# Transposes of activations in a gated-delta attention and feed-forward layer: one DMA of 128x1024 each instead of TensorE blocks and eight DMAs of 128x128

### Which function is being tuned?

```python
# attention, per position t (state S, 16 heads of 64)
mixed = silu(causal_conv4(x @ W_qkv.T));  q, k, v = split(mixed);  z = x @ W_z.T
S = S * exp(g_t);  delta = (v_t - S k_t) * beta_t;  S = S + k_t delta;  o_t = S q_t
h = o * silu(z);  h = h * rsqrt(mean(h*h) + eps) * norm_weight
x = layernorm(x + h @ W_out.T)

# feed-forward
def act_quant(x):  scale = 127 / clip(max(abs(x), axis=-1), 1e-5); return round(x*scale) / scale
def weight_quant(w): scale = 1 / clip(mean(abs(w)), 1e-5); return clip(round(w*scale), -1, 1) / scale
def bitlinear(x, w): return act_quant(x) @ weight_quant(w).T
gate = silu(bitlinear(x, w_gate));  up = bitlinear(x, w_up)        # 1024 -> 4096
x = layernorm(x + bitlinear(gate * up, w_down))                    # 4096 -> 1024
```

### What was edited?

In the feed-forward, TensorE's transposes and ScalarE's copies are taken out. SyncE issues one transposing DMA of 128x1024 per tile for x (`sync_xt`) and four per tile for h (`sync_ht`), each straight from SBUF to SBUF. The four for h wait until the down product of the tile before has read `hqfm`, and stand in SyncE's order ahead of the load of the next `x1g`; the one for x stands at the end of the loop's body. In the attention, eight DMAs of 128x128 become one of 128x1024. Semaphore counts follow.

```diff
...
@@ -473,9 +471,7 @@
             e.wait_ge(s_hn, p + 1)
             if p >= 1:
                 wait_filled(e, ("OUT", p - 1, 1))
-            for ic in range(8):
-                e.dma_start(out=hnfm[:, ic * 128:(ic + 1) * 128], in_=hn[:, ic * 128:(ic + 1) * 128],
-                            transpose=True).then_inc(s_hnf, 16)
+            e.dma_start(out=hnfm[:].rearrange("p (i c) -> p i c", i=8), in_=hn[:], transpose=True).then_inc(s_hnf, 16)
         sync_w(e, t, 2)
         if has_tile(t):
             if t >= 2:
@@ -499,20 +495,39 @@
             e.wait_ge(s_pr, t - 2)
         e.dma_start(out=x1g[t % 3][:], in_=x1_d[t * 128:(t + 1) * 128, :]).then_inc(s_x1[t % 3], 16)
 
+    def sync_xt(e, t):
+        e.wait_ge(s_xq, t + 1)
+        if t >= 2:
+            e.wait_ge(s_up, 8 * (t - 1))
+        e.dma_start(out=xqfm[:, (t % 2) * 1024:(t % 2) * 1024 + 1024].rearrange("p (i c) -> p i c", i=8), in_=xq[:],
+                    transpose=True).then_inc(s_xqf, 16)
+
+    def sync_ht(e, t, q):
+        e.wait_ge(s_hq, 4 * t + q + 1)
+        if t >= 1:
+            e.wait_ge(s_dn, t)
+        e.dma_start(out=hqfm[:, q * 1024:(q + 1) * 1024].rearrange("p (i c) -> p i c", i=8),
+                    in_=hq[:, q * 1024:(q + 1) * 1024], transpose=True).then_inc(s_hqf[q], 16)
+
     def sync_ffn(e):
         e.wait_ge(s_x1s[0], 16 * (NTT // 2))
         e.wait_ge(s_x1s[1], 16 * (NTT // 2))
+        sync_x1g(e, 0)
+        wait_codes_stored(e, 2)
+        e.dma_start(out=wd8[:], in_=w8_d[2]).then_inc(s_w8l[2], 16)
+        sync_xt(e, 0)
         for t in range(NTT + 2):
-            if t == 0:
-                sync_x1g(e, 0)
-                wait_codes_stored(e, 2)
-                e.dma_start(out=wd8[:], in_=w8_d[2]).then_inc(s_w8l[2], 16)
+            if 1 <= t <= NTT:
+                for q in range(4):
+                    sync_ht(e, t - 1, q)
             if t + 1 < NTT:
                 sync_x1g(e, t + 1)
             if t >= 2:
                 p = t - 2
                 e.wait_ge(s_po, p + 1)
                 e.dma_start(out=out_d[p * 128:(p + 1) * 128, :], in_=ot[p % 2][:]).then_inc(s_out[p % 2], 16)
+            if t + 1 < NTT:
+                sync_xt(e, t + 1)
         e.wait_ge(s_out[0], 16 * (NTT // 2))
         e.wait_ge(s_out[1], 16 * (NTT // 2))
 
@@ -857,7 +872,7 @@
         if u not in unit_at:
             return
         wait_bank_free(e, u)
-        e.wait_ge(s_hnf, 128 * (tau + 1))
+        e.wait_ge(s_hnf, 16 * (tau + 1))
         if tau == 0:
             e.wait_ge(s_wov, 2)
         for m in range(8):
@@ -1021,30 +1036,6 @@
                 e.wait_ge(s_gc, 2)
             pe_slot(e, t)
 
-    TB = [psolC.bitcast(BF16), pmisc.bitcast(BF16)]
-
-    def pe_xt(e, t):
-        e.wait_ge(s_xq, t + 1)
-        if t >= 1:
-            e.wait_ge(s_hqf, 4 * (t - 1))
-        for ic in range(8):
-            r = e.transpose(TB[0][:, ic * 128:(ic + 1) * 128], in_=xq[:, ic * 128:(ic + 1) * 128], identity=identB[:])
-        r.then_inc(s_xqm, 1)
-
-    def pe_ht(e, t, q):
-        e.wait_ge(s_hq, 4 * t + q + 1)
-        if q >= 2:
-            e.wait_ge(s_hqf, 4 * t + q - 1)
-        elif q == 0:
-            e.wait_ge(s_xqf, min(t + 2, NTT))
-        else:
-            e.wait_ge(s_hqf, 4 * t)
-        for i in range(8):
-            kk = 8 * q + i
-            r = e.transpose(TB[q % 2][:, i * 128:(i + 1) * 128], in_=hq[:, kk * 128:(kk + 1) * 128],
-                            identity=identB[:])
-        r.then_inc(s_hqm, 1)
-
     def pe_gu(e, t, cc):
         n = 8 * t + cc
         xb = (t % 2) * 1024
@@ -1071,7 +1062,7 @@
             e.wait_ge(s_w8l[2], 16)
         for kk in range(32):
             if kk % 8 == 0:
-                e.wait_ge(s_hqf, 4 * t + kk // 8 + 1)
+                e.wait_ge(s_hqf[kk // 8], 16 * (t + 1))
             for oc in range(2):
                 r = e.matmul(psolA if oc == 0 else psolB, lhsT=hqfm[:, kk * 128:(kk + 1) * 128],
                              rhs=wd8[:, kk * 1024 + oc * 512: kk * 1024 + (oc + 1) * 512],
@@ -1081,19 +1072,12 @@
     def pe_ffn(e):
         e.wait_ge(s_w8l[0], 128)
         e.wait_ge(s_w8l[1], 128)
-        pe_xt(e, 0)
         for t in range(NTT):
-            e.wait_ge(s_xqf, t + 1)
+            e.wait_ge(s_xqf, 16 * (t + 1))
             for cc in range(8):
                 pe_gu(e, t, cc)
-                if t >= 1 and cc < 4:
-                    pe_ht(e, t - 1, cc)
-                if t + 1 < NTT and cc == 5:
-                    pe_xt(e, t + 1)
             if t >= 1:
                 pe_down(e, t - 1)
-        for q in range(4):
-            pe_ht(e, NTT - 1, q)
         pe_down(e, NTT - 1)
 
 
@@ -1249,7 +1233,7 @@
         if not has_tile(p):
             return
         e.wait_ge(s_rs, p + 1)
-        e.wait_ge(s_hnf, 128 * p)
+        e.wait_ge(s_hnf, 16 * p)
         e.tensor_tensor(out=heads(hn[:], 16), in0=heads(OW[:], 16),
                         in1=rsm[:].unsqueeze(2).broadcast_to([128, 16, 64]), op=ALU.mult).then_inc(s_hn, 1)
 
@@ -1367,7 +1351,7 @@
         e.tensor_scalar(out=xqy[:], in0=src[:], scalar1=xsc[:, 2:3], scalar2=MAGIC, op0=ALU.mult,
                         op1=ALU.add).then_inc(s_xqy, 1)
         e.wait_ge(s_xqy, t + 1)
-        e.wait_ge(s_xqm, t)
+        e.wait_ge(s_xqf, 16 * t)
         e.tensor_scalar(out=xq[:], in0=xqy[:], scalar1=-MAGIC, scalar2=None, op0=ALU.add).then_inc(s_xq, 1)
 
     def v_h(e, t, cc):
@@ -1393,9 +1377,9 @@
         e.drain()
         e.reciprocal(out=hsc[:, 2:3], in_=hsc[:, 1:2]).then_inc(s_sc, 1)
         e.tensor_mul(out=hsc[:, 4 + t % 2:5 + t % 2], in0=hsc[:, 1:2], in1=srep[:, 2:3])
-        if t >= 1:
-            e.wait_ge(s_hqm, 4 * t)
         for q in range(4):
+            if t >= 1:
+                e.wait_ge(s_hqf[q], 16 * t)
             e.wait_ge(s_ya, 4 * t + q + 1)
             e.tensor_scalar(out=hq[:, q * 1024:(q + 1) * 1024], in0=h2[:, q * 1024:(q + 1) * 1024],
                             scalar1=-MAGIC, scalar2=None, op0=ALU.add).then_inc(s_hq, 1)
@@ -1630,16 +1614,7 @@
         for t in range(T0, TN):
             s_slot(e, t)
 
-    def a_xt(e, t):
-        e.wait_ge(s_xqm, t + 1)
-        e.activation(out=xqfm[:, (t % 2) * 1024:(t % 2) * 1024 + 1024], in_=TB[0], func=AF.Copy).then_inc(s_xqf, 1)
-
-    def a_ht(e, t, q):
-        e.wait_ge(s_hqm, 4 * t + q + 1)
-        e.activation(out=hqfm[:, q * 1024:(q + 1) * 1024], in_=TB[q % 2], func=AF.Copy).then_inc(s_hqf, 1)
-
     def s_ffn(e):
-        a_xt(e, 0)
         for t in range(NTT):
             for cc in range(8):
                 n = 8 * t + cc
@@ -1649,16 +1624,10 @@
                     e.wait_ge(s_h, n - 1)
                 e.activation(out=sil[:, (cc % 2) * 512:(cc % 2) * 512 + 512], in_=psg, func=AF.Silu,
                              scale=xsc[:, 4 + 2 * (t % 2):5 + 2 * (t % 2)]).then_inc(s_sil, 1)
-                if t >= 1 and cc < 4:
-                    a_ht(e, t - 1, cc)
-                if t + 1 < NTT and cc == 5:
-                    a_xt(e, t + 1)
             e.wait_ge(s_sc, t + 1)
             for q in range(4):
                 e.activation(out=h2[:, q * 1024:(q + 1) * 1024], in_=h2[:, q * 1024:(q + 1) * 1024], func=AF.Identity,
                              scale=hsc[:, 2:3], bias=mgc[:, 0:1]).then_inc(s_ya, 1)
-        for q in range(4):
-            a_ht(e, NTT - 1, q)
 
     with es:
         with nc.Block() as blk:
```

More of the change, by code:

```diff
@@ L139, in build_nc @@
     s_xq = sem("v_xq")
-    s_xqm = sem("xq_transposed")
-    s_xqf = sem("xq_copied")
+    s_xqf = sem("xq_transposed")
     s_g = sem("gate_mm")
@@ L149, in build_nc @@
     s_hq = sem("v_hq")
-    s_hqm = sem("hq_transposed")
-    s_hqf = sem("hq_copied")
+    s_hqf = [sem("hq_transposed%d" % i) for i in range(4)]
     s_dn = sem("down_mm")
```

### What does the profiler show before the change?

The page is one execution under the profiler, slowest core; times in us unless marked ns, Lnnn a source line. Parts: engine busy times, 40 slices in busy tenths (PEclk is TensorE's granted clock), DMA queues, the critical chain, the costliest instruction groups (busy, mean ns, idle before and its releaser), DMA issues.

```text
span 2910.3 us, 79607 instructions; the slowest of 8 cores (2894.8 to 2910.3 us)
## 1 busy us (share of the span) xinstructions
PE 2590.0 (89%) x30793; PEld 1532.4 (53%) x30918; DVE 1753.4 (60%) x3058; ACT 1397.6 (48%) x1893; POOL 759.7 (26%) x726
## 2 busy tenths in 40 slices
PE   5888888888888888886549999999999999999998
PEld 4566666665666566564324444444444444444444
DVE  2576777777777778777735455455455455455453
ACT  3667666666666667565214333333333333333332
POOL 2445564554555465454200000000000000000000
PEclk9899999999999999998669999999999999999999
DMA  9343334334433334433520000000000000000000
GB/s 188 97 118 114 107 126 135 122 114 126 126 112 125 129 112 134 132 102 114 193 101 15 23 22 30 23 23 30 23 22 30 23 23 30 23 22 30 23 23 22
DMA packets 108732, 224.43 MB, mean 77 GB/s; under 512 B 48976, under 2 KB 61392, under 8 KB 107728
## 3 DMA queue, kind: packets, MB, share of 16 engines
q1 hardware_dynamic: 104480, 203.53, 20.8%
q0 software_dynamic: 3888, 15.80, 3.2%
HBM read 180.54 MB, written 46.14 MB: 78 GB/s over the span
## 4 chain that ended last, share of the span: by engine, by line
PE 73%; DVE 7%; issue 7%; SPq 6%; DMA 3%; POOL 2%; ACT 1%; DVEq 0%; POOLq 0%; ACTq 0%
PE Fp L1056 15%; PE Fp L1076 15%; PE Fp L1063 15%; SPq L477 6%; PE Gp L721 5%; PE Gp L864 4%; PE Fp L899 4%; PE Gp L751 3%; PE Gp L738 2%; PE Gp L793 2%; PE Gp L1044 2%; PE Fp L907 2%; DMA hnfm<-hn 2%; DVE x1t L1263 1%; POOL rsm L645 1%
## 5 line engine op out<-in xcount | busy, mean ns | idle before, releaser
L1056 PE MATMUL Fp<-wg,xqfm 128*128 128x512 fp8e4 x2048 | 485.5, 380 | 1.3 <-ACT xqfm L1635 1.3
L1063 PE MATMUL Fp<-wu,xqfm 128*128 128x512 fp8e4 x2048 | 484.7, 380 | 0.0
L1076 PE MATMUL Fp<-wd,hqfm 128*128 128x512 fp8e4 x2048 | 447.2, 379 | 0.0
L1650 ACT ACTIVATE sil<-Fp,xsc 128x512 f32<-128x512 f32 x256 | 176.1, 688 | 562.1 <-PE Fp L1056 562.0
L1380 DVE SCALAR_TENSOR_TENSOR h<-Fp,xsc,sil 128x512 f32<-128x512 f32 x256 | 192.0, 750 | 371.5 <-PE Fp L1063 368.7
L702 POOL TENSOR_TENSOR lnv<-lnv,mhalf 128x1 f32<-128x1 f32 x32 | 17.6, 549 | 1404.0 <-DVE lnv L1420 1404.0
L1063 PEld LDWEIGHTS Fp<-wu,xqfm 128*128 128x128 bf16 x2048 | 200.7, 98 | 242.6 <-issue 1.6
L1076 PEld LDWEIGHTS Fp<-wd,hqfm 128*128 128x128 bf16 x2048 | 200.3, 98 | 241.4
L1056 PEld LDWEIGHTS Fp<-wg,xqfm 128*128 128x128 bf16 x2048 | 194.1, 98 | 207.3 <-issue 3.2
L721 PE MATMUL Gp<-xfm,wqkvT 128*128 128x256 bf16 x2048 | 248.8, 275 | 39.0 <-ACT qkvs L1493 24.3
L721 PEld LDWEIGHTS Gp<-xfm,wqkvT 128*128 128x128 bf16 x2048 | 192.2, 98 | 68.5 <-issue 42.2
(11 more groups left out here) (182 smaller groups left out, 4350.5 us busy)
## 6 DMA issues: line engine op xcount, KB each, us to landing
wblk<-w SPq DMA_DIRECT2D x192, 512.0 KB, 5.5
x1t<-x SPq DMA_DIRECT2D x32, 512.0 KB, 4.7
x1s<-x1t SPq DMA_DIRECT2D x32, 512.0 KB, 2.9
x1g<-x1s SPq DMA_DIRECT2D x32, 512.0 KB, 3.2
out<-ot SPq DMA_DIRECT2D x32, 512.0 KB, 2.6
w8s<-w8o SPq DMA_DIRECT2D x96, 128.0 KB, 4.3
xfm<-xT POOLq DMA_DIRECT2D x15, 512.0 KB, 6.7
hnfm<-hn SPq DMA_TRANSPOSE x256
```

The source lines that it names most:

```text
L1056: r = e.matmul(psg, lhsT=xqfm[:, xb + ic * 128: xb + (ic + 1) * 128], rhs=wg8[:, ic * INNER + cc * 512: ic * INNER + (cc + 1) * 512], star ...
L1063: r = e.matmul(psu, lhsT=xqfm[:, xb + ic * 128: xb + (ic + 1) * 128], rhs=wu8[:, ic * INNER + cc * 512: ic * INNER + (cc + 1) * 512], star ...
L1076: r = e.matmul(psolA if oc == 0 else psolB, lhsT=hqfm[:, kk * 128:(kk + 1) * 128], rhs=wd8[:, kk * 1024 + oc * 512: kk * 1024 + (oc + 1) * ...
L1650: e.activation(out=sil[:, (cc % 2) * 512:(cc % 2) * 512 + 512], in_=psg, func=AF.Silu, scale=xsc[:, 4 + 2 * (t % 2):5 + 2 * (t % 2)]).then ...
```

### How fast was the old version?

| | |
|---|---|
| time, median of 3 runs | 2921.01 us (2914.54 to 3063.32) |
| the profiled execution's own time | 2911.88 us |
| its span (slowest core; all cores 2894.8 to 2910.3) | 2910.3 us |
| granted TensorE clock, mean over the span | 0.962 |
| PE busy | 2590.0 us (89%) |
| DVE, ACT, POOL busy | 60%, 48%, 26% |
| PE busy from 1450 to 2800 us | 1306.0 of 1350 us, granted clock 0.98 |
| DMA engines' busy share from 1450 to 2800 us | 0.08 |
| chain that ended last: PE; SyncE's eight transposing DMAs (L477); landing of `hnfm` | 73%; 6%; 2% of the span |
| PE idle before L864, waiting for the landing of `hnfm` | 67.7 us in all |
| issue to landing of one `x1g` load | 3.2 us |
| SyncE's queue held by one plain 512 KB DMA (x1g load or out store) | 0.33 us |
| one SyncE DMA_TRANSPOSE of 128x128 on its queue (min, median, max) | 1093, 1234, 2652 ns |

### What happened to the run time?

Change in run time: -3.2%.

The changed kernel took 2815.01 us (median of 4 runs, 2811.4 to 2853.02), the kernel before beside it 2915.38 us (median of 3 runs, 2914.54 to 2921.01): 100 us less. The ratio over these runs, the slowest of 2853.02 us included, is 0.968, with a 95% interval of 0.9576 to 0.9784: faster by 3.2%. In some executions of these kernels one die or both run at a lower granted clock and take longer, and the times, medians and ratios of this document leave those out (a fourth run of the kernel before, 3063.32 us, makes its median 2918.2 and the difference 103 us). Traces are compared on core 3 unless another is named; its granted clock was 0.962 before and 0.965 after.

What follows compares the result with a forecast made beforehand. TensorE paces the feed-forward until, at 6.3 us a transpose, SyncE's queue delays the x1g load and stalls VectorE. 2921 us before, plus 290 in the feed-forward, minus 50 in the attention: 3160 us, range 2780 to 3420.

Steps and rivals of the forecast that it cites:

- the other outcome: Whole kernel: a transpose costs mostly per instruction (below 3.5 us), nothing stalls, about 2785 us; faster by over 2% given 0.36.
- TensorE's time freed: Feed-forward: removing TensorE's transposes frees about 0.43 us five times a tile, 2.2 us, 69 us over 32 tiles.
- ScalarE's copies were off the path: Feed-forward: ScalarE's copies are not on the path; no time was assigned to them.
- The queue's time for a transpose of 128x1024: SyncE's queue: about a third of a microsecond fixed, the rest growing with the blocks; estimated 6 to 7.5 us.
- The 290 us of slowdown: Feed-forward: at 6.3 us a transpose the period is 52.7 us, 9 us worse, 290 us over 32 tiles.
- The stall: Feed-forward: x1g load lands after four h transposes plus 3.2 us; VectorE stalls, and PSUM banks of the last pairs with it.
- The part of the period that it held fixed: Feed-forward: quantizing, next h, up, gate and down products, issue and load: 27.5 us beside four transposes.
- The attention: Attention: one DMA of 6.3 us for 10.5 gives back about 50 us; below 3.5 us a transpose, 60 to 80.

### Why was the prediction wrong?

It named slower, 3160 us, and the kernel became faster, 2815 us. Its range, 2780 to 3420 us, held that time only because it reached to the other outcome that it described, a transpose that costs by the instruction (2785 us); it thought a slowdown the likelier. The main cause of the measured gain is that TensorE, which was busy without a gap in the feed-forward, no longer spends 2.2 us a tile on transposes, and that the DMAs which took these over cost SyncE's queue only 1.22 us each and so delay nobody there. With TensorE's transposes put back beside the DMAs, their results unused, 71 to 75 of the 100 us were lost again. The rest is the attention: with one DMA for eight there, and nothing else changed, the kernel before gained 33 us, and some 6 us were lost again between the two phases.

- **TensorE's time freed: right.** The prediction compared a gate and up pair with a transpose beside it (3.89 us) with one without (3.46 us) and summed to 2.2 us a tile, 69 us in all. The period of the down products went from 43.67 to 41.44 us, and the stretch from the first gate to the last down product shrank by 67.9 us on core 3. That ScalarE's copies were off the path was right too: with TensorE's transposes back but without these copies the period was 43.68 us again.
- **The queue's time for a transpose of 128x1024: the step that failed.** The prediction took a third of a microsecond as fixed and the rest of the 1.3 us of a 128x128 as growing with the blocks, and came to 6 to 7.5 us. By that rule its own numbers give 8.1 (0.33 and eight times 0.97), so the 6.3 in its sum has no working behind it. On the chip the time goes by the instruction: medians of 1202 ns for 128x128, 1216 for 128x256 and 1217 for 128x1024 (h; 1294 for the attention's). The fixed part had been borrowed from another kind of instruction, the plain load (0.33 us), and no row held a transpose of a second width. The 290 us of slowdown stood on this number.
- **The stall: right as a mechanism, absent at the true cost.** The prediction had the h transposes delay the load of x (`x1g`) that stands behind them in the queue, with VectorE and then TensorE waiting, above 3.5 us a transpose. At 1.3 us there is none: the load was issued 5.5 us after the down product's end and needed about 10 us later. With h transposed in pieces of 128x256, a quarter of h held the queue 5.0 to 5.4 us and the kernel took 3134.7 us; with pieces of 128x128 it took 3758.0 us, with VectorE idle 29 us a tile for that load. The part of the period that it held fixed, 27.5 us, was some 2.5 to 3 us short in both: the load landed later, and TensorE's granted clock had fallen in the stall (0.50 in an up product that took 3.34 to 3.57 us instead of 1.89). No run lies between 1.3 and 5 us a quarter, so where the stall begins is not shown.
- **The attention: a gain set too high.** The prediction gave 50 us at 6.3 us a transpose and 60 to 80 at under 3.5. At the true 1.29, with one transpose for eight and nothing else changed, the kernel gained 33 us (ratio 0.9885, 0.9865 to 0.9904), though by an estimate from one tile some 290 us of the queue were freed, and though these eight DMAs held 6% of the span (some 175 us) in the chain that ended last. From 100 to 1300 us TensorE had waited 27.6 us for the transposed heads; that wait was gone, and its wait for the state that VectorE writes grew from 17.8 to 30.6 us.
- **Not foreseen: 6.5 us lost between the phases.** The first product of the feed-forward now waits for a DMA issued after the 4 MB load of the down codes; it started 8.2 us after the issue, where such a transpose has a median landing of 3.1 us. The DMA engines' busy share over these 8.2 us was 0.97. That the load is the reason is an inference from this and from their order; no run moved the load.

The page "DMA: Bandwidth & Descriptors" of the Trainium skill, section "Rules for kernel authors", advises to coalesce many small transfers into a large one, and to issue a DMA early and wait for it late. The runs agree on both: four transposes of 128x1024 against 32 of 128x128 with the same bytes are 2815 against 3758 us, and the landing of an h transpose (median 2.8 us) is hidden by the eight pairs of products that TensorE runs before it needs it.

### What carries over to other kernels?

Where TensorE is full and SyncE and the DMA engines have room, as in this feed-forward, a transpose through the DMAs can cost nothing if it is issued in one wide instruction and its result is wanted well after it lands. Before pricing a wider form of an instruction, look for two sizes of it in the traces; with only one size, hold both "by the instruction" and "by the width" open. Here the two lay 20 us of queue time a tile apart, and one meant a gain and the other a loss. A DMA's place in its queue matters as much as its cost: what stands behind it (here a load that VectorE needs) is what stalls.

### What did the runs show of the hardware?

- A DMA transpose from SBUF to SBUF held SyncE's queue 1202, 1216 and 1217 ns (medians, h in the feed-forward) at widths of 128, 256 and 1024 columns of 128 partitions in bf16; a plain load of 512 KB held it about 0.33 us in the kernel before.
- Its landing after the issue grew little: medians of 2.3 us at 128 and 256 columns, 2.8 us at 1024 (h; 3.1 for x), and 5.3 us in the attention, where the DMA engines were busier (0.43 of the stretch from 100 to 1300 us, against 0.23 in the feed-forward).
- Five transposes of 256 KB a tile took the DMA engines' busy share in the feed-forward from 0.07 to 0.23 on core 3 without slowing TensorE, which stayed busy throughout at a granted clock of 1.00 (2.4 GHz); stalls of 27 us a tile brought the mean to 0.79, and the product right after a stall took 3.34 us at a granted clock of 0.50, the lower level of 1.2 GHz.
